# A Mamba-style mixer and a mixture of experts: narrow products packed side by side, and an operation order on VectorE

### What is the reference?

```python
mod = (silu(c) @ wmod).reshape(4, 6, 1, 512)            # modulation rows, 4 batches
sa, ca, ga, sb, cb, gb = (mod[:, i] for i in range(6))
ga = (2 * (ga >= 0) - 1) * maximum(abs(ga), 0.25)       # gb likewise
h = layernorm(x) * (1 + ca) + sa
# mixer (Mamba-2): 64 heads of 16 channels, state of 128, 512 tokens per batch
z, xBC, dt = split(h @ W_in * mup)
xBC = silu(causal_conv4(xBC)); dt = softplus(dt + dt_bias); dA = exp(-dt * exp(A_log))
y = scan(state = state * dA + dt * x * B;  y = C . state) + D * x
g = y * silu(z)
g = g * rsqrt(mean(g ** 2) + EPS) * norm_w              # the sums of squares
x = x + ga * (g @ W_out)                                # the residual
h = layernorm(x) * (1 + cb) + sb                        # the norm behind it
x = x + gb * moe(h)                                     # 32 experts, 4 per token
```

### What was edited?

Modulation rows: rows 0 and 1 go to partitions 0 and 32 of one bank, rows 2 to 5 to partitions 0, 32, 64 and 96 of another, with the products of the rows of a bank interleaved. Rows 2 to 5 are made at one step, -9, and not at the steps -12 to -9; VectorE finishes two rows a step at -8 and -7, and `tables`, the store of the rows and the load of `wout` come a step later. Sums of squares: the weight is 32 columns of ones and `sq` moves; tiles go to four strips of partitions, and a second product (`sum`), of the copied bank with ones, adds the strips. The residual moves from the end of step 3 to step 4, behind the mask product, the norm from step 5 to 6; `h2T` and `lg` come a step later. The decay sums (`cumT`) leave behind the silu of their step. The bank plan counts the step at which a bank is freed.

```diff
-    if a == 7 and c > 0:
-        names += [("h2T", c - 1)]
+    if a == 0 and c > 1:
+        names += [("h2T", c - 2)]
-    if a == 2 and c > 1:
+    if a == 3 and c > 1:
         names += [("lg", c - 2)]
     if a == 2 and 0 < c <= CHUNKS:
-        names += [("wo", c - 1, 1)]
+        names += [("wo", c - 1, 1), ("sum", c - 1)]
...
-                closed[place[tile][0]] = at
+                closed[place[tile][0]] = (n + (1 if name[0] in LEFT_NEXT else 2), at)
...
+        mod_at = {j: (slice(32 * (j % 2 if j < 2 else j - 2), ... + BATCH), int(j > 1)) for j in range(6)}
...
                     elif kind == "ss":
                         pe.wait_ge(s_sq, 2 * (u + 1))
                         for k in range(8):
-                            last = nc.tensor.matmul(t[:, 0:1], sq[:, k, :], ones[:, 0:1], start=(k == 0), stop=(k == 7))
+                            last = nc.tensor.matmul(t[32 * (k % 4):32 * (k % 4 + 1), 0:P], ones[:, 0:32], sq[:, k, :],
+                                                    start=(k < 4), stop=(k >= 4))
+                    elif kind == "sum":
+                        was_read(pe, ("ss", u))
+                        last = nc.tensor.matmul(t[:, 0:1], sqs[:, :], ones[:, 0:1], start=True, stop=True)
...
-                def mod_row(j):
-                    pe.wait_ge(s_wm[j], 16)
-                    if j >= 2:
-                        pe.wait_ge(s_row2, j - 1)
+                def mod_rows(js):
+                    for j in js:
+                        pe.wait_ge(s_wm[j], 16)
                     for k in range(KH):
-                        last = nc.tensor.matmul(bank[j % 2][0:BATCH, :], sct[:, k, :], wm[j][:, k, :], start=(k == 0),
-                                                stop=(k == KH - 1))
-                    last.then_inc(s_mod, 1)
+                        for j in js:
+                            rows, i = mod_at[j]
+                            last = nc.tensor.matmul(bank[i][rows, :], sct[:, k, :], wm[j][:, k, :], start=(k == 0),
+                                                    stop=(k == KH - 1))
+                            if k == KH - 1:
+                                last.then_inc(s_mod, 1)
...
-                    if -12 <= n <= -9:
-                        mod_row(n + 14)
+                    if n == -9:
+                        mod_rows(range(2, 6))
...
                     elif kind == "ss":
-                        reads(name, nc.vector.tensor_scalar(ss[:, :], t[:, 0:1], 0.25 / DI, EPS, ALU.mult, ALU.add))
+                        reads(name, nc.vector.tensor_copy(sqs[:, :], t[:, 0:P]))
+                    elif kind == "sum":
+                        reads(name, nc.vector.tensor_scalar(ss[:, :], t[:, 0:1], 0.25 / DI / 32, EPS, ALU.mult, ALU.add))
...
+                    if a == 4 and 0 < c <= CHUNKS:
+                        residual_sum(c - 1)
                     for name in works_at(n - 1):
-                        leave(name)
+                        if name[0] != "cumT":
+                            leave(name)
...
                             silu(tile)
+                    for name in works_at(n - 1):
+                        if name[0] == "cumT":
+                            leave(name)
...
-                    if -11 <= n <= -8:
-                        mod_row(n + 13)
-                    if n == -7:
+                    if n in (-8, -7):
+                        mod_row(2 * n + 18)
+                        mod_row(2 * n + 19)
+                    if n == -6:
                         tables()
...
-                    if a == 3 and 0 < c <= CHUNKS:
-                        residual_sum(c - 1)
-                    if a == 5 and 0 < c <= CHUNKS:
+                    if a == 6 and 0 < c <= CHUNKS:
                         dve.wait_ge(s_rs2, c)
```

More of the change, by code:

```diff
@@ L53 @@
 TRIO = 3
-ALL_STEPS = range(-STEPS, CHUNKS * NG + NG + 3)
+ALL_STEPS = range(-STEPS, CHUNKS * NG + NG + 4)
 CHANNEL_STEPS = {3: [0], 4: [1, 2], 5: [3, 4], 6: [5, 6], 7: [7], 8: [8], 10: [9]}
 GATE_STEPS = {11: [0], 12: [1, 2], 13: [3, 4], 14: [5, 6], 15: [7]}
+LEFT_NEXT = ("cb", "inter", "ss", "sum", "u", "lg", "dt", "cum", "cumT")
 TURN_STEPS = {9: [0], 10: [1], 11: [2], 12: [3], 15: [4]}
@@ L125, in plan_banks @@
 def plan_banks():
-    uses, closed, place, is_open = [0] * 8, [0] * 8, {}, set()
+    uses, closed, place, is_open = [0] * 8, [(-99, 0)] * 8, {}, set()
     at = 0
@@ L224, in mixer @@
         sq = sb("sq", [P, 8, P])
+        sqs = sb("sqs", [P, P])
         lg = sb("lg", [P, EXP])
@@ L236, in mixer @@
         before = cbm[0]
-        rest = soft[0:HEADS, 1:3, :].rearrange("p a b -> p (a b)")
+        rest = sq[0:HEADS, 0:2, :].rearrange("p a b -> p (a b)")
         h2T = soft
-        modr = wout[0:BATCH, 0:6, :].rearrange("p a b -> p (a b)")
+        mod_at = {j: (slice(32 * (j % 2 if j < 2 else j - 2), 32 * (j % 2 if j < 2 else j - 2) + BATCH), int(j > 1))
+                  for j in range(6)}
         wm = [yg[:, :, :, :].rearrange("p i (k a) t -> p (i k) (a t)", a=4)]
@@ L420, in _ @@
                             sp.dma_start(zw_d[2 * (n + 14) + k], zw[n + 14][:, :, k * UT:(k + 1) * UT]).then_inc(s_zw_d, 16)
-                    if n == -7:
+                    if n == -6:
                         sp.wait_ge(s_row, 1)
-                        sp.dma_start(mod_d[:, :], modr).then_inc(s_rows, 16)
-                    if n == -6:
-                        sp.wait_ge(s_rows, 16)
+                        for j in range(2, 6):
+                            rows, i = mod_at[j]
+                            sp.dma_start(mod_d[:, j * HID:(j + 1) * HID], wout[rows, i, :]).then_inc(s_rows, 16)
+                    if n == -5:
+                        sp.wait_ge(s_rows, 64)
                         sp.dma_start(wout[:, :, :], w_out).then_inc(s_wo, 16)
@@ L449, in _ @@
                         decay_rows(2 * u + 1, 1)
-                    if a == 4 and 0 < c <= CHUNKS:
+                    if a == 5 and 0 < c <= CHUNKS:
                         sp.wait_ge(s_x2b, c)
                         sp.dma_start(x2_d[(c - 1) * P:c * P, :], x2[:, :]).then_inc(s_sx, 16)
-                    if a == 6 and 0 < c <= CHUNKS:
+                    if a == 7 and 0 < c <= CHUNKS:
                         sp.wait_ge(s_h2, c)
@@ L602, in work @@
                     close_bank(name, last)
-                def mod_row(j):
-                    pe.wait_ge(s_wm[j], 16)
-                    if j >= 2:
-                        pe.wait_ge(s_row2, j - 1)
+                def mod_rows(js):
+                    for j in js:
+                        pe.wait_ge(s_wm[j], 16)
                     for k in range(KH):
-                        last = nc.tensor.matmul(bank[j % 2][0:BATCH, :], sct[:, k, :], wm[j][:, k, :], start=(k == 0),
-                                                stop=(k == KH - 1))
-                    last.then_inc(s_mod, 1)
+                        for j in js:
+                            rows, i = mod_at[j]
+                            last = nc.tensor.matmul(bank[i][rows, :], sct[:, k, :], wm[j][:, k, :], start=(k == 0),
+                                                    stop=(k == KH - 1))
+                            if k == KH - 1:
+                                last.then_inc(s_mod, 1)
                 pe.wait_ge(s_silu_c, 1)
-                mod_row(0)
-                mod_row(1)
+                mod_rows(range(2))
                 pe.wait_ge(s_row2, 2)
                 pe.wait_ge(s_const, 5)
-                for j in range(8):
-                    last = nc.tensor.transpose(bank[2][:, 4 * j:4 * j + 4], modr[:, P * j:P * (j + 1)],
-                                               ident[0:BATCH, 0:BATCH])
+                for j in range(2):
+                    rows, i = mod_at[j]
+                    for k in range(KH):
+                        last = nc.tensor.transpose(bank[2 + j][:, 4 * k:4 * k + 4],
+                                                   wout[rows, i, P * k:P * (k + 1)], ident[rows, rows])
                 last.then_inc(s_modT, 1)
@@ L669, in leave @@
                         if u == 0:
-                            act.wait_ge(s_modc, 1)
+                            act.wait_ge(s_modc, 2)
                         t = filled(act, tile)
@@ L729, in leave @@
                         act.wait_ge(s_alog, min((u + 1) // 2 + 2, UNITS))
-                        act.wait_ge(s_parts, 3 * min(u // 2 + 2, UNITS))
                         t = filled(act, tile)
@@ L739, in squares @@
                     nc.scalar.activation(sq[:, part, :], yg[:, c % 2, part, :], ACT.Square).then_inc(s_sq, 1)
-                for m in range(-STEPS, CHUNKS * NG + NG + 5):
+                for m in range(-STEPS, CHUNKS * NG + NG + 6):
                     c, a = divmod(m, NG)
@@ L856, in norm_rows @@
                 def norm_rows(c):
-                    was_read(pool, ("ss", c))
+                    was_read(pool, ("sum", c))
```

(12 more changed lines are left out.)

### What does the profiler show before the change?

The page is one execution under the profiler, slowest core; times in us unless marked ns, Lnnn a source line. Parts: engine busy times, 40 slices in busy tenths (PEclk is TensorE's granted clock), DMA queues, the critical chain, the costliest instruction groups (busy, mean ns, idle before and its releaser), DMA issues. The chain is left out here.

```text
span 1392.9 us, 20564 instructions
## 1 busy us (share of the span) xinstructions
PE 1219.8 (88%) x6550; PEld 743.3 (53%) x6550; DVE 883.6 (63%) x1608; ACT 476.3 (34%) x1033; POOL 484.3 (35%) x414
## 2 busy tenths in 40 slices
PE   5889998989989899999898527999999999999950
PEld 2366665666666666666574325444444444444420
DVE  3779768697587874976776484444444444444437
ACT  1245534444445443444443113222222222222210
POOL 6031331333413233134143222444444444444420
PEclk9999999999999989999999756999999999999985
DMA  9542322332224312322210197968898998955548
GB/s 333 167 155 63 108 59 65 103 108 74 74 71 115 108 38 87 86 88 61 86 46 25 38 361 280 342 141 248 249 359 225 312 290 235 291 95 93 95 102 330
DMA packets 96741, 216.14 MB, mean 155 GB/s; under 512 B 18420, under 2 KB 43252, under 8 KB 91636
## 3 DMA queue, kind: packets, MB, share of 16 engines
q1 hardware_dynamic: 71192, 159.61, 34.0%
q0 software_dynamic: 18848, 46.02, 15.5%
q10 hardware_dynamic: 6592, 9.13, 1.9%
HBM read 168.26 MB, written 46.47 MB: 154 GB/s over the span
## 5 line engine op out<-in xcount | busy, mean ns | idle before, releaser
L1646 PE MATMUL bank<-wr,xT 128*128 x672 | 303.1, 594 | 0.2 <-issue 0.2
L525 PE MATMUL bank<-hT,wring 128*128 128x256 f32 x1152 | 269.6, 384 | 1.7 <-ACT hT L674 1.7
L525 PEld LDWEIGHTS bank<-hT,wring 128*128 128x128 f32 x1152 | 214.4, 192 | 42.6 <-issue 17.6
L1604 POOL DMA_INDIRECT acc_d<-yo,idx x82 | 130.1, 1587 | 242.2 <-DVE yo L1735 237.9
L1646 PEld LDWEIGHTS bank<-wr,xT 128*128 128x128 f32 x672 | 128.1, 191 | 160.2 <-issue 160.2
L1713 DVE TENSOR_TENSOR gu<-bank,br 128x512 f32<-128x512 f32 x84 | 58.1, 692 | 220.4 <-PE bank L1646 220.4
L1157 DVE TENSOR_TENSOR M<-M,cbm 128x1024 f32<-128x1024 f32 x128 | 190.0, 1487 | 10.5 <-ACT M L750 10.3
L750 ACT ACTIVATE M<-bank 128x512 f32<-128x512 f32 x256 | 138.6, 596 | 143.8 <-PE bank L487 143.5
L1662 PE MATMUL bank<-wr,at 128*128 x328 | 154.5, 593 | 0.0
L1695 ACT ACTIVATE at<-bank 128x256 f32<-128x256 f32 x83 | 31.8, 383 | 338.6 <-PE bank L1653 338.6
L591 PE MATMUL bank<-wout,yg 128*128 128x512 f32 x256 | 128.4, 648 | 0.0
(11 more groups left out here) (236 smaller groups left out, 1598.6 us busy)
## 6 DMA issues: line engine op xcount, KB each, us to landing
wr<-in_wexp SPq DMA_DIRECT2D x32, 1536.0 KB, 9.4
wring<-in_w_in SPq DMA_DIRECT2D x40, 512.0 KB, 4.4
wring<-zw_d SPq DMA_DIRECT2D x32, 512.0 KB, 3.8
br<-in_bexp SPq DMA_DIRECT2D x32, 512.0 KB, 10.1
acc_d<-zero SPq DMA_DIRECT2D x2, 4352.0 KB, 19.0
x_in<-in_x SPq DMA_DIRECT2D x8, 512.0 KB, 5.2
x<-in_x SPq DMA_DIRECT2D x16, 256.0 KB, 4.0
x_d<-x SPq DMA_DIRECT2D x16, 256.0 KB, 3.9
```

The source lines that it names most:

```text
L525: last = nc.tensor.matmul(t[:, side * UT:(side + 1) * UT], w[:, k, side * P:(side + 1) * P], hT[:, k, :], start=(k == 0), stop=(k == KH - 1))
L1604: pool.indirect_dma_start(acc_d[s % 2], rows(s), yo[s % 4][:, :], None, compute_op=ALU.add).then_inc(scattered[s % 2], 16)
L1646: product = nc.tensor.matmul(GUB[c][:, :], xT[c][:, k * P:(k + 1) * P], part(wr, rings[u + LAG], k * 2 * FF, 2 * FF), start=(k == 0), stop ...
```

### How long did it take before?

| what | value |
|---|---|
| median of 3 runs | 1391.98 us (1391.55 to 1409.54) |
| the profiled execution's own time, its span | 1394.62 us, 1392.9 us |
| TensorE busy in the span | 1219.8 us (88%) |
| VectorE, ScalarE, GpSimd busy | 883.6, 476.3, 484.3 us |
| TensorE busy in 190 to 290 us / 740 to 780 us | 94.96 of 100 us / 30.38 of 40 us |
| VectorE busy in the same two | 80.59 of 100 us / 26.92 of 40 us |
| sums of squares on TensorE (L585) | 256 passes, 29.5 us busy |
| first product of the decay exponents (L487) | at 85.31 us, after 3.13 us of waiting for a DMA |

### What was predicted before the run?

TensorE, almost without a pause in the mixer's first 780 us, sets when the experts start, so mixer gains shift the end one for one. Gains of 14, 6 and 10 us sum to 30, 24 kept: 1368 us, range 1355 to 1383.

### Faster or slower?

The kernel now needs 0.66% less time.

The changed kernel takes 1387.77 us (median of 20 runs, 1381.54 to 1392.11). Timed beside it on the same chips, the kernel before takes 1397.79 us (20 runs, 1387.75 to 1409.54), more than the 1391.98 us of its first three runs, from which the forecast counted. The runs of the kernel before scatter over 22 us, the longer ones at a lower granted clock (of 30 runs beside the first experiments, 1388.23 us at a mean of 0.947, 1409.43 us at 0.928). The ratio is 0.9934, 95% interval 0.9911 to 0.9957: 0.7% faster, some 10 us, where 24 us were forecast. The time lies outside the range.

The account below looks back on a forecast made before the run.

Parts of the forecast that it names:

- narrower sums of squares: Mixer, TensorE: four 32-column strips plus a second small product take 0.9 us per chunk, not 1.84; 14 us over 16 chunks.
- four modulation rows packed side by side: Start of the kernel: four rows in the time of one remove VectorE's waits; 6 us counted, TensorE 14 us lighter.
- a new order on VectorE: Mixer: residual behind one more masked decay product, decay sums behind silu; removes 10 us of 38 us of TensorE's waits.
- a discount: Whole kernel: new waits on VectorE, about 80% busy, and the last chunk's later norm cut 30 us to 24 us.
- VectorE's waits for single rows: Start: waits of 5.0, 1.4 and 1.3 us for modulation rows leaving TensorE one at a time would be removed.
- The 0.9 us per chunk: Sums of squares on TensorE: sixteen strip passes of 0.64 us plus a second small product of about 0.3 us.
- the waits it was taken from: TensorE's mixer waits: 7.6 and 5.8 us for the residual's first operation, 24.5 us for the masked decay product.
- The counter-case: Chunk starts: later norm holds GpSimd's inputs back, TensorE waits about 2.5 us at each of 16, 40 us; near 1402 us.

### Why was the prediction wrong?

The forecast was 30 us of gains in three terms (14 us for narrower sums of squares, 6 us for four modulation rows packed side by side, 10 us for a new order on VectorE), 24 us after a discount. The change won some 10 us. Its three parts, by the medians of runs that hold one or two of them: the new order alone 1387.4 us against 1398.0 us before, so 10.6 us won; the narrow sums of squares on top of it 1381.6 us, 5.8 us more; the packed modulation rows on top of both 1387.8 us, 6.2 us lost (17 of the 20 runs with packed rows took longer than all but one of the 8 with the rows one by one). **The main cause of the small gain: the packed rows, forecast to win 6 us, cost 6 us, and of the 14 us of the narrow sums only 5.8 us were left, because TensorE's waits grew.** The forecast time is off by 6 us more, because it was counted from 1392 us, the median of three runs, and 20 runs of the kernel before gave 1398 us.

**The rows: the wrong sign.** The step that failed was that VectorE's waits for single rows (5.0, 1.4 and 1.3 us) would vanish, and that the first chunk would start as much earlier. They moved. The changed kernel waits 7.3 us in the same stretch, for the step sizes, ScalarE's copy and the rows. In all eight kernels (before, changed and six variants, with the rows single or packed, early or late, and TensorE idle or kept busy) VectorE had the first decay sums ready, and their store was issued, between 72.2 and 75.3 us. After it comes one more stop: the store shared the queues with a 2 MB load of the output weights, whose place in memory holds the rows until they are stored. In the changed kernel the store went out 1.7 us earlier than before (72.24 and 73.91 us), but the next loads, which wait for it to land, came 6.3 us behind it and not 4.4; with the big load issued later it was 2.2 us. So the first exponents came at 85.31 us before and at 85.08 us after. With the new order and the narrow sums but the rows one by one they came at 86.26 us: at this point packing is worth 1.2 us, not 6.

**What the rows cost.** The first chunk lost more than that. From the first exponents to VectorE's first mask product of the second chunk:

| kernel | stretch | mean clock share in it | TensorE busy from 54 to 75 us |
|---|---|---|---|
| before | 35.27 us | 1.00 | 13.8 us |
| new order alone | 35.27 us | 1.00 | 12.8 us |
| order and sums, rows one by one | 35.25 us | 1.00 | 12.8 us |
| changed | 39.92 us | 0.87 | 8.5 us |
| changed, rows three steps earlier | 38.30 us | 0.91 | 10.0 us |
| changed, products in the first pauses | 37.31 us | 0.94 | 8.1 us |
| changed, products in the pauses right ahead | 36.69 us | 0.95 | 17.6 us |
| changed, output weights loaded late | 38.04 us | 1.00 | 8.1 us |

The whole 4.6 us of the changed kernel lie in two places where the same products of TensorE ran at 1.2 GHz, in part or throughout: the first of the rows below, and the other two with the sixteen mask products ahead of them (1.08 us against 0.65 us). Before:

```profile
85.75 3.62 PE L525 MATMUL bank<-hT,wring 128*128 128x256 f32 x16
...
99.26 1.98 PE L580 MATMUL bank<-x_t,B_t 128*128 128x512 f32 x4
101.08 1.89 PE L525 MATMUL bank<-hT,wring 128*128 128x256 f32 x8
```

After:

```profile
85.52 5.30 PE L530 MATMUL bank<-hT,wring 128*128 128x256 f32 x16
...
101.16 3.78 PE L585 MATMUL bank<-x_t,B_t 128*128 128x512 f32 x4
104.73 2.65 PE L530 MATMUL bank<-hT,wring 128*128 128x256 f32 x8
```

With 28 products that nobody reads in the pauses right ahead of the chunk, the first of the two places ran at full clock and the second was shorter: 3.2 of the 4.6 us came back. So TensorE's idle time ahead of the chunk has a part in the loss. The Trainium skill's page "TensorE: Matmul & The Clock Gate", section "HAM oscillation — how this bites in real kernels", describes a loss of this kind: waits for a transfer between groups of products bring the low clock back, and the next group starts at it. The changed kernel agrees ahead of the chunk, though its pause there is a wait for VectorE and not for a transfer: at 70.31 us, behind 4.67 us of waiting, eight passes took 3.78 us, against 1.99 us at 50.92 us.

What makes the clock fall inside the first chunk is not shown. It was full again from 76 to 84 us in the changed kernel as before. Right ahead of its first exponents the kernel before paused 3.13 us and kept the full clock, the changed one paused 2.65 us and lost it. And the kernel with packed rows and the output weights loaded late was idle as long from 54 to 75 us and kept the full clock through its first chunk. Its 38.04 us have another reason: VectorE scales the output weights there and comes late to the mask product that ends the stretch, when TensorE is eight passes further on. So in one profile each, three of three kernels with single rows kept the full clock, and four of five with packed rows lost it in part. Over all runs the mean clock of the whole execution was 0.934 to 0.942 with the new order, the narrow sums and the rows one by one (8 runs), 0.927 to 0.936 with packed rows (20 runs), and 0.934 to 0.942 with the products in the pauses ahead (12 runs); these means count the pauses too, where the clock costs little. The profiled spans of the kernels with single and with packed rows differ by 4.4 us, their medians by 6.2 us, so 1.8 us stay open.

**The sums: right in work, wrong in time.** The 0.9 us per chunk was right: 1.84 us became 0.65 + 0.28 us. Between the kernel with the new order alone and the one with the narrow sums too, TensorE's busy time in fourteen chunks falls by 20.8 us, 13 of it the sums themselves; its idle time rises by 14.4 us, which leaves 6.4 us. The waits for VectorE's mask, for the residual and for ScalarE's copy of the convolution, and one for a bank, go from 29.6 to 43.8 us. So the work saved came back whole as waits, and what is left goes with a mean clock of 0.99 in place of 0.97, which nothing here explains. The forecast knew of the waits ("VectorE [...] will take some of it back") and kept 6 us for them, of all terms together; they were 14 us for this one.

**The order: right in size, by luck in part.** 10 us were forecast and 10.6 us measured. But the waits it was taken from, 37.9 us, only fell to 31.3 us, and with the narrow sums they are back at 40.1 us. In the fourteen chunks 7.5 us of TensorE's idle time went, and 3.6 us of its busy time. Of the idle time 3.7 us are waits for the residual (13.4 to 9.7 us) and 3.4 us waits for ScalarE's exponents (7.2 to 3.8 us), which the forecast did not name; the wait for the mask product, the largest of its three, stayed (18.2 and 18.5 us). Which of the moved operations did it is open, since they were not run one by one. The end paid 3 us of it back: from the sixteenth chunk's first mask product to the end it takes 646.4 us before, 649.3 us with the new order and 650.2 us in the changed kernel.

**The counter-case** that the forecast named, GpSimd's inputs held back by the later norm, did not come: between 120 and 780 us TensorE waits for GpSimd once, 1.5 us, for the norm's output.

### What carries over to other kernels?

Work taken off the busiest engine counts only up to the next engine's list. Before a wait is booked as won, follow what its engine does next: here VectorE had the first decay sums ready within 3 us of each other in all eight kernels, however the rows were made. And an engine that gets done sooner but has nothing to bring forward may pay with its clock: look at the granted clock in the stretch behind the pause, and in more than one profile, since one of the five kernels with packed rows kept the full clock.

### What did the runs show of the hardware?

Four modulation rows side by side, 32 columns apart, take TensorE as long as one alone at full clock: 3.6 us, 47.4 to 51.0 us. The store of the decay sums (64x3x256 of two bytes) had landed, by the next loads, which wait for it, 2.2 us after its issue with the queues free and 6.3 us with a 2 MB load issued 7 us ahead of it; in the kernels with that load ahead it was 4.0 to 7.9 us. The same sixteen passes of 128x256 took TensorE 3.62 us at a granted clock of 1.00 and 5.30 us where the clock was 0.71 on average (85.1 to 91.0 us); four passes of 128x512 took 1.98 us and 3.78 us.
